# Two mixtures of experts: the first weights of expert 0 on centred sums, the reciprocal deviation multiplied in afterwards

## The diff under test

Expert 0's hidden products no longer take `xn` but `xg`, which is gamma times the centred sums, with beta as a 129th column. VectorE multiplies the results by the reciprocal deviations of the images and adds column 129 to the bias; ScalarE's Silu then reads SBUF. Expert 0 has three banks of PSUM (3, 3 and 2 tiles of the hidden layer) instead of two. Expert 1's first weights come before expert 0's second weights. The logits come behind all of expert 0's first weights. Ln reads the variance in PSUM itself, with epsilon as its bias. One half of `xn` is made by ScalarE. GpSimd copies beta. The last raw convolution is split into its two halves around the variance, and the warming matmuls behind the variance are gone.

```diff
 def mixture(l):                                 # ScalarE
-    act.wait_ge(ve_ready, l + 1)
-    step(act.activation(rs[:, 3, :], rs[:, 0, :], ACT.Ln))
+    act.wait_ge(xc_ready, l + 1)
+    act.activation(xg[l][:, 1, 0:B], xc[:, 1, :], ACT.Copy, scale=gb[:, l, 0, 1:2]).then_inc(xg_ready, 1)
+    act.wait_ge(ln_var, l + 1)
+    act.activation(rs[:, 3, :], bank[7][:, 0:B], ACT.Ln, bias=cst[:, C_EPSX:C_EPSX + 1]).then_inc(log_ready, 1)
+    act.wait_ge(log_ready, l + 1)
     act.activation(rs[:, 1, :], rs[:, 3, :], ACT.Exp, scale=-0.5).then_inc(sd_ready, 1)
+    act.wait_ge(xr_ready, l + 1)
+    act.activation(xn[:, 1, :], xc[:, 1, :], ACT.Identity, bias=gb[:, l, 1, 1:2],
+                   scale=gb[:, l, 0, 1:2]).then_inc(xn_ready, 1)
...
     table("silu_and_others")
-    for e in range(E):
+    for i, (_, lo, hi) in enumerate(XG_BANKS):
+        act.wait_ge(zr_ready, 3 * l + i + 1)
+        for ht in range(lo, hi):
+            ins = act.activation(h_t[:, 0, ht, :], h_t[:, 0, ht, :], ACT.Silu, bias=b1x[:, ht:ht + 1])
+            if ht % 4 == 3:
+                ins.then_inc(z_free, 1)
+    for e in range(1, E):
...
                                                 # TensorE
-    keep_warm(5, 4)
+    if l == 0:
+        pe.wait_ge(raw_ready, TILES - 4)
+        first_conv(3, 0, TILES - 1, [0])
+    else:
+        keep_warm(5, 4)
     pe.wait_ge(ln_sq, l + 1)
     ...
     ins.then_inc(ln_var, 1)
     if l == 0:
-        raw_conv(TILES - 1)
-        keep_warm(5, 6)
-    else:
-        keep_warm(5, 14)
-    pe.wait_ge(xn_ready, l + 1)
+        first_conv(3, 0, TILES - 1, [1]).then_inc(raw_done, 1)
+
+    def first_expert():
+        g = l * E
+        pe.wait_ge(beta_in, NL)
+        pe.wait_ge(xg_ready, 2 * (l + 1))
+        pe.wait_ge(ld_w1[g % SLOTS], 16 * (g // SLOTS + 1))
+        ...
+        for b, lo, hi in XG_BANKS:
+            for ht in range(lo, hi):
+                c = (ht - lo) * (B + 1)
+                for k in range(KD):
+                    ins = mm(bank[b][:, c:c + B + 1], w1r[g % SLOTS][:, k, ht * P:(ht + 1) * P],
+                             xg[l][:, k, :], start=k == 0, stop=k == KD - 1)
+            ins.then_inc(zx_done if lo == 0 else z_done, 1)
...
+    first_expert()
+    pe.wait_ge(xn_ready, 2 * (l + 1))
+    for k in range(KD):
+        ins = mm(bank[7][:, D:D + E], xn[:, k, :], wg[:, l, k, :], start=k == 0, stop=k == KD - 1)
+    ins.then_inc(logits_done, 1)
+    first_weights(1, 0)
+    first_weights(1, 1)
     for e in range(E - 1):
-        first_weights(e, 0)
-        ...
-        first_weights(e, 1)
+        if e > 1:
+            first_weights(e, 0)
+            first_weights(e, 1)
         second_weights(e)
...
                                                 # VectorE
     dv.tensor_tensor(xn, xc, xc, ALU.mult).then_inc(ln_sq, 1)
+    dv.tensor_scalar(xg[l][:, 0, 0:B], xc[:, 0, :], gb[:, l, 0, 0:1], None, ALU.mult).then_inc(xg_ready, 1)
+    dv.wait_ge(log_ready, l + 1)
...
+    def scale_hidden(i, done, count):
+        b, lo, hi = XG_BANKS[i]
+        dv.wait_ge(done, count)
+        v = bank[b][:, 0:(hi - lo) * (B + 1)].rearrange("p (t n) -> p t n", n=B + 1)
+        dv.tensor_tensor(b1x[:, lo:hi].unsqueeze(2), v[:, :, B:B + 1],
+                         b1[:, l, lo:hi].unsqueeze(2), ALU.add)
+        dv.tensor_tensor(h_t[:, 0, lo:hi, :], v[:, :, 0:B], spread(rs[:, 2, :], 1, [P, hi - lo, B]),
+                         ALU.mult).then_inc(zr_ready, 1)
+
+    scale_hidden(0, zx_done, l + 1)
     dv.wait_ge(logits_done, l + 1)
     ...
     dv.tensor_scalar(gcol[:, 0:1], gcol[:, 1:2], -1.0, None, ALU.mult).then_inc(negmax_ready, 1)
+    scale_hidden(1, z_done, 2 * E * l + 1)
+    scale_hidden(2, z_done, 2 * E * l + 2)
```

More of the change, by code:

```diff
@@ L51 @@
 C_EPS = C_TRI + E * E
-C_HALF = C_EPS + 1
+C_EPSX = C_EPS + 1
+C_HALF = C_EPSX + 1
 C_END = C_HALF + 2 * TILE_IMGS
@@ L89, in constant_table @@
     t[:, C_EPS] = EPS
+    t[:, C_EPSX] = EPS * PIX * PIX
     t[:, C_LN:C_LN + P] = 1.0 / D
@@ L219, in build_program @@
         gate7 = in_st(B)
+        b1x = in_st(HT)
+        xg = [v[:, 0:KD * (B + 1)].rearrange("p (k b) -> p k b", k=KD) for v in (xc2[:], sq[:])]
+        XG_BANKS = ((0, 0, 3), (1, 3, 6), (6, 6, HT))
         ffn = sb("ffn", [P, KD, B])
@@ L245, in build_program @@
         pool_ready, xn_ready = sem("pool_ready"), sem("xn_ready")
+        xc_ready, xg_ready, beta_in, log_ready, xr_ready, zx_done, zr_ready = (
+            sem(n) for n in ("xc_ready", "xg_ready", "beta_in", "log_ready", "xr_ready", "zx_done", "zr_ready"))
         ln_mean, ln_sq, ln_var, ve_ready, sd_ready = (sem(n) for n in ("ln_mean", "ln_sq", "ln_var", "ve_ready", "sd_ready"))
@@ L370, in pool_add @@
                 po.tensor_tensor(v, v, zc[:, t % 2, m, :].rearrange("p (h n) -> p h n", h=2), ALU.add).then_inc(pool_added, 1)
+            po.wait_ge(ld_cst, 16)
+            for l in range(NL):
+                po.tensor_copy(xg[l][:, :, B:B + 1], gb[:, l, 1, :].unsqueeze(2)).then_inc(beta_in, 1)
             l5, l6 = TILES - 3, TILES - 2
@@ L724, in raw_conv, with first_conv @@
                 first_conv(t % 4, 0, t).then_inc(raw_done, 1)
-            def first_conv(b, n, t):
-                for k in range(KD):
+            def first_conv(b, n, t, ks=range(KD)):
+                for k in ks:
                     for h in range(2):
@@ L752, in mixture @@
                 if l == 0:
-                    raw_conv(TILES - 1)
-                    keep_warm(5, 6)
-                else:
-                    keep_warm(5, 14)
-                if l == 0:
-                    pe.wait_ge(ld_cst, 16)
-                pe.wait_ge(xn_ready, l + 1)
+                    first_conv(3, 0, TILES - 1, [1]).then_inc(raw_done, 1)
[4 more added lines that the diff above has]
+                    pe.wait_ge(ld_w1[g % SLOTS], 16 * (g // SLOTS + 1))
+                    if l == 0:
+                        pe.wait_ge(raw_ready, TILES - 2)
+                    else:
+                        pe.wait_ge(z_free, 2 * (g - 2) + 2)
+                    for b, lo, hi in XG_BANKS:
[5 more added lines that the diff above has]
+                        ins.then_inc(zx_done if lo == 0 else z_done, 1)
                 def first_weights(e, b):
@@ L765, in first_weights @@
                     if g < 2:
-                        pe.wait_ge(raw_ready, TILES)
+                        pe.wait_ge(raw_ready, TILES - 1 + b)
                     else:
@@ L810, in last_expert @@
                     ins.then_inc(y_done, 1)
-                for e in range(E - 1):
-                    first_weights(e, 0)
[L814 to L817, removed]
-                    first_weights(e, 1)
+                first_expert()
[5 more added lines that the diff above has]
+                first_weights(1, 1)
+                for e in range(E - 1):
+                    if e > 1:
+                        first_weights(e, 0)
+                        first_weights(e, 1)
                     second_weights(e)
@@ L1072, in mixture @@
                 dv.wait_ge(ln_mean, l + 1)
-                step(dv.tensor_tensor(xc, pool, spread(bank[4][:, 0:B], 1, [P, KD, B]), ALU.subtract))
+                dv.tensor_tensor(xc, pool, spread(bank[4][:, 0:B], 1, [P, KD, B]), ALU.subtract).then_inc(xc_ready, 1)
+                dv.wait_ge(xc_ready, l + 1)
                 dv.tensor_tensor(xn, xc, xc, ALU.mult).then_inc(ln_sq, 1)
-                dv.wait_ge(ln_var, l + 1)
+                dv.tensor_scalar(xg[l][:, 0, 0:B], xc[:, 0, :], gb[:, l, 0, 0:1], None, ALU.mult).then_inc(xg_ready, 1)
+                dv.wait_ge(log_ready, l + 1)
                 dv.tensor_scalar(rs[:, 0, :], bank[7][:, 0:B], EPS * PIX * PIX, None, ALU.add).then_inc(ve_ready, 1)
@@ L1079, in mixture @@
                 refine(step, rs[:, 0, :], rs[:, 1, :], rs[:, 2, :], rs[:, 3, :])
[L1080 to L1084, removed]
+                dv.tensor_tensor(xc, xc, spread(rs[:, 2, :], 1, [P, KD, B]), ALU.mult).then_inc(xr_ready, 1)
+                dv.wait_ge(xr_ready, l + 1)
+                dv.tensor_scalar(xn[:, 0, :], xc[:, 0, :], gb[:, l, 0, 0:1], gb[:, l, 1, 0:1],
+                                 ALU.mult, ALU.add).then_inc(xn_ready, 1)
+                def scale_hidden(i, done, count):
[7 more added lines that the diff above has]
+                scale_hidden(0, zx_done, l + 1)
                 lg, ex, w, rank, sel = (gate[:, i, :] for i in (0, 1, 2, 3, 4))
                 dv.wait_ge(logits_done, l + 1)
-                step(dv.tensor_tensor(lg, bank[6][:, 0:E], bg[:, l, :], ALU.add))
+                step(dv.tensor_tensor(lg, bank[7][:, D:D + E], bg[:, l, :], ALU.add))
                 step(dv.tensor_reduce(gcol[:, 1:2], lg, AX_X, ALU.max))
                 dv.tensor_scalar(gcol[:, 0:1], gcol[:, 1:2], -1.0, None, ALU.mult).then_inc(negmax_ready, 1)
+                scale_hidden(1, z_done, 2 * E * l + 1)
+                scale_hidden(2, z_done, 2 * E * l + 2)
                 lj, le = spread(lg, 1, [P, E, E]), spread(lg, 2, [P, E, E])
```

## What the kernel has to compute

```python
x_pool = x.mean(axis=(2, 3))
mu = x_pool.mean(-1, keepdims=True)
var = x_pool.var(-1, keepdims=True)
x_norm = (x_pool - mu) / jnp.sqrt(var + EPS) * gamma + beta
logits = x_norm @ wg.T + bg
top_vals, top_idx = jax.lax.top_k(logits, 2)
gate_w = softmax(top_vals)                      # 2 of 8 experts
h = silu(einsum('bd,ehd->beh', x_norm, w1) + b1)   # hidden 1024
expert_out = einsum('beh,edh->bed', h, w2) + b2
ffn_out = einsum('bed,be->bd', expert_out, combine)
return x + ffn_out[:, :, None, None]
```

## Baseline

| | us |
|---|---|
| median of 3 runs (555.88 to 557.87) | 557.8 |
| the profiled execution: its time | 557.97 |
| the profiled execution: its span | 555.8 |
| PE (matmul) busy | 499.6 (90%) |
| VectorE (DVE) busy | 347.5 (63%) |
| ScalarE (ACT) busy | 348.7 (63%) |

### One profiled run, no edit

One profiled execution on the slowest core, in us unless ns is written; L12 is line 12 of the kernel. 1 busy time (PEld: TensorE's weight loads), 2 busy tenths in 40 slices (PEclk: granted clock), 3 DMA queues, 4 the chain that ended last, 5 costly groups with the idle time before them and its releaser, 6 DMA issues. The chain is left out here.

```text
span 555.8 us, 17960 instructions
## 1 busy us (share of the span) xinstructions
PE 499.6 (90%) x7888; PEld 373.0 (67%) x7888; DVE 347.5 (63%) x544; ACT 348.7 (63%) x642; POOL 34.3 (6%) x51
## 2 busy tenths in 40 slices
PE   3889999899999999999999999989898989988870
PEld 1379999899987775666666756667666666665650
DVE  5830002310029667766767677667879989999877
ACT  1233333333347888787877887876858869788643
POOL 0000000000000000000000000000010220312523
PEclk9999999999999999999999999999999999999975
DMA  8999986476000000000000000000000211102223
GB/s 341 415 420 390 349 310 264 152 274 256 1 2 3 4 4 1 2 4 2 2 2 3 4 1 4 2 3 2 2 3 4 77 40 40 61 20 77 78 75 151
DMA packets 12267, 53.45 MB, mean 96 GB/s; under 512 B 1176, under 2 KB 1432, under 8 KB 8096
## 3 DMA queue, kind: packets, MB, share of 16 engines
q1 hardware_dynamic: 12048, 52.19, 24.5%
q10 hardware_dynamic: 144, 0.13, 0.1%
HBM read 43.93 MB, written 8.39 MB: 94 GB/s over the span
## 5 line engine op out<-in xcount | busy, mean ns | idle before, releaser
L934 PEld LDWEIGHTS psum<-s_src,g_sb 128*64 128x64 f32 x2560 | 79.8, 138 | 31.8 <-issue 23.4
L1209 DVE TENSOR_TENSOR st<-arena 128x576 f32<-128x576 f32 x128 | 90.8, 751 | 0.8
L934 PE MATMUL psum<-s_src,g_sb 128*64 128x64 f32 x2560 | 88.7, 224 | 0.0
L911 PE MATMUL psum<-c2w,out 64*64 64x320 f32 x1024 | 85.1, 442 | 0.8 <-DVE arena L1290 0.8
L512 ACT ACTIVATE g_sb<-psum 128x640 f32<-128x640 f32 x128 | 83.3, 709 | 1.0 <-PE psum L911 0.9
L426 ACT ACTIVATE s_src<-psum,cst 128x128 f32<-128x128 f32 x128 | 36.5, 370 | 68.6 <-PE psum L772 68.5
L504 ACT ACTIVATE s_src<-psum 128x1152 f32<-128x1152 f32 x64 | 72.0, 1125 | 11.7 <-PE psum L890 11.7
L885 PEld LDWEIGHTS psum<-cst,st 128*128 128x128 f32 x512 | 55.0, 141 | 29.3 <-issue 23.1
L885 PE MATMUL psum<-cst,st 128*128 128x128 f32 x512 | 70.3, 280 | 3.4 <-issue 2.2
L772 PE MATMUL psum<-st,arena 128*128 128x128 f32 x512 | 60.5, 276 | 0.2 <-issue 0.2
L772 PEld LDWEIGHTS psum<-st,arena 128*128 128x128 f32 x512 | 59.4, 192 | 1.4 <-issue 0.5
(11 more groups left out here) (150 smaller groups left out, 624.2 us busy)
## 6 DMA issues: line engine op xcount, KB each, us to landing
arena<-in_w SPq DMA_DIRECT2D x32, 1024.0 KB, 7.9
x<-in_x SPq DMA_DIRECT2D x16, 512.0 KB, 9.9
out_y<-x SPq DMA_DIRECT2D x15, 512.0 KB, 3.1
c2w<-in_c2w SPq DMA_DIRECT2D x1, 640.0 KB
cst<-in_consts SPq DMA_DIRECT2D x1, 546.5 KB, 16.0
out_y<-x SPq DMA_DIRECT2D x2, 256.0 KB, 2.6
offw<-in_offw SPq DMA_DIRECT2D x2, 144.0 KB
c3w<-in_c3w SPq DMA_DIRECT2D x2, 128.0 KB
```

What stands on the lines that cost most here:

```text
L911: ins = mm(bank[(3, 6)[i] + h][tap * CB:(tap + 1) * CB, 0:GW], out1[r, c:c + PIX], c2w[r, l, tap, :], start=True, stop=True)
L934: ins = mm(bank[5][h * CB:(h + 1) * CB, c:c + PIX], g_sb[:, n % 2, i, h, j * CB:(j + 1) * CB], s_src[:, n % 2, chunk, i * PIX:(i + 1) * PI ...
L1209: dv.tensor_tensor(st[:, 2 * (n % 2) + h, :].rearrange("p (k a b) -> p k a b", k=TAPS, a=IMG_H), spread(hats[:, w % 4, h, q, 1], 3, full), ...
```

## A guess before measuring

The prediction took TensorE to bound the mixtures, so its time without useful work counts. It took 4.7 us (second mixture) and 3.9 us (first) off 557.8 us, giving 549.2 us, range 546.8 to 552.6.

## On the chip

Change in run time: -0.75%.

| | us |
|---|---|
| before, median of 12 runs (555.62 to 557.96) | 556.51 |
| changed, median of 12 runs (551.23 to 555.71) | 552.75 |
| ratio | 0.9925, 95% interval 0.9909 to 0.9942 |
| profiled execution of the changed kernel: its time / its span | 551.53 / 549.5 |

The change makes the kernel 0.75% faster, 4.2 us by the ratio. Forecast were 549.2 us, 8.6 us less than the 557.8 us of the three runs known then; the median lies 0.15 us above the upper end of the range. Taken from the twelve-run median of before, 556.51 us, the same 8.6 us would have given 547.9 us.

What follows compares the result with a forecast made beforehand.

Steps and rivals of the forecast that it cites:

- What bounds the mixtures: Inside both mixtures: TensorE is the bound, busy 40.00 of 40.00 us in the middle of the second.
- Expert 0 on the centred sums fills the 3.2 us: Second mixture: expert 0 starts right behind the variance, filling about 3.2 us until then spent mostly on warming matmuls.
- expert 1's first weights fill the 1.64 us wait for ScalarE: Both mixtures: about 3.7 us of needed work put before expert 0's second weights fills TensorE's 1.64 us wait.
- The Silus come in time: Second mixture: first Silu at 102.4 us, before expert 0's second weights at about 103.6.
- Weights and constants don't hold it up: First mixture: weights take 2.5 us for 1 MB, constants landed at 26.0, so expert 0 starts at about 29.5.
- The remaining 395 us shift as a whole: Behind the mixtures: nothing waits for an outside time, so the whole 4.7 and 3.9 us gain is kept.
- The feared fall of the clock: Mixtures: without warming matmuls a wait lowers the granted clock, experts run at half speed, about 562 us; chance of slower 0.03.

## Review

### Why the prediction was half right

The main cause of the outcome: the change gained 8.7 us in the two mixtures, as forecast, and gave 3.3 us back within 25 us behind them, because it has 96 TensorE instructions fewer. That moved two fetches of TensorE's instructions into the first two offset convolutions of the bottlenecks, rows of 144 short matmuls, and TensorE stopped inside of them for 1.40 and 1.67 us. With 24 small unused matmuls put into idle time at the very start of the changed kernel, and nothing else altered, the ratio to the kernel before went from 0.9925 to 0.9855 (549.18 against 558.15 us), a gain of 8.1 us, and the two stops were gone. That the number of instructions decides is shown by this; that TensorE waits for the fetched instructions is inferred from the times of the fetches.

- **What bounds the mixtures: right.** The prediction took TensorE for the bound, and the time in which it did nothing useful for time on the path. The mixtures ended at 152.06 us instead of 160.75.
- **Expert 0 on the centred sums fills the 3.2 us, and expert 1's first weights fill the 1.64 us wait for ScalarE: right as a pair.** The forecast sum of 4.7 us for the second mixture and 3.9 us for the first was 8.6, the traces show 8.7: 5.1 and 3.6 us. That the two misses cancel is luck; 3.2 and 1.64 also make 4.8, not 4.7. Separately the two parts are not additive. With the old kernel's expert 0 and only expert 1's first weights moved ahead of expert 0's second weights, the bottlenecks started 3.43 us earlier and the kernel took 554.22 us, ratio 0.9927, as much as the whole change. With expert 0 on the centred sums but expert 1's first weights left where they were, the mixtures ended 1.8 us later than before the change, and the kernel took 565.14 us, ratio 1.0122: the Silus depend on the logits, so TensorE waited 3.67 us per mixture behind the first weights instead of ahead of them, and ran the next 16 matmuls in 5.38 us instead of 3.69.
- **The Silus come in time: right, with nothing to spare.** They started at 98.31 us, and the second weights at 99.73, just as expert 1's first weights ended. Where TensorE did wait for them, with the order as before, the second weights started 1.43 us after the first Silu; here it was 1.42 us.
- **Weights and constants don't hold it up: right.** Expert 0 started at 29.86 us where 29.5 was forecast; the 0.4 us were there before the mixture began (its mean product started at 26.45 against 26.00).
- **"The remaining 395 us shift as a whole": wrong, and this is the step that failed.** From the first to the third offset convolution TensorE took 22.32 us instead of 19.03. The step took a stretch with unchanged instructions for one with unchanged time. The number of instructions ahead of it had changed, and with it where in the stretch each 16 KB of instructions ends. In the trace of before, fetches had started at 156.96, 164.92 and 168.63 us, the last two 0.1 and 0.3 us before a convolution ended: 96 instructions less were enough to pull them well inside. Both directions were tried. Padding the changed kernel removes the breaks. Taking 24 warming matmuls from the old one makes its first convolution break after 134 of 144 matmuls, for 1.80 us; this kernel (563.85 us) also lost clock, so its time sizes nothing.
- **The feared fall of the clock: not in the change, but real.** In the changed kernel the granted clock stays at 1.00 in the mixtures, since no such wait is left. Where an altered kernel left TensorE idle for 3.2 to 3.7 us in the second mixture, the granted clock was 0.50 to 0.53 right behind.
- **The starting point was high.** The forecast was taken off 557.8 us, the median of three runs; twelve runs have 556.51 us. So the 0.15 us by which the result lies outside the range makes the forecast look better than it was: in gain, 8.6 us were forecast and 4.2 us measured.
- **What of the difference stays open.** The two profiled executions lie 6.4 us apart in span, the ratio says 4.2. Of the 6.4 us, 1.0 comes at the tail, where the old kernel's profiled execution spent 19.9 us at half clock and the new one's 14.1. That the clock is the reason isn't shown: the kernel with expert 1's weights moved alone had 18.7 us at half clock in that tail and lost 1.0 us there against the old one. The twelve runs of the changed kernel reach from 551.23 to 555.71 us at mean clocks of 0.976 to 0.987. Where the clock was lost in those that weren't traced isn't known.

The packets of TensorE's instruction queue have 16,384 bytes each, 63 in every trace. Within the experts none of them left a gap of over 0.2 us between weight loads. In rows of short matmuls they did: TensorE stopped for 1.40, 1.67 and 1.62 us in the changed kernel, and for 1.69 us in the one before. The Trainium skill, page "Runtime: NRT & Kernel Launch", section "Instruction fetch mechanics", says that instructions are refilled in blocks of 16 KiB, 256 instructions, over a DMA queue of the sequencer's own, and that the cost of crossing a block is mostly hidden. The packets' size agrees. That the cost is hidden holds within the experts and not in these rows, where the measurement decides.

With expert 1's first weights left behind expert 0's second weights, the granted clock was 0.50 for 3.4 us from 105.95 us, behind the 3.67 us wait, and then 1.00 again while the experts ran; 0.50 is the level of 1.2 GHz and 1.00 that of 2.4 GHz. The Trainium skill, page "TensorE: Matmul & The Clock Gate", section "What's actually happening", says that the clock gate has these two levels, that the lower one is the default, and that activity releases it. The records agree.

### What to carry to other kernels

When independent work is moved into a wait, follow the next dependent step too: here starting expert 0 early lost time by itself (ratio 1.0122), moving expert 1's first weights ahead won 0.7% by itself, and both together won 8.7 us where they act. And when a change alters the number of instructions on an engine that runs long rows of very short instructions later, look at the instruction queue's packets in the trace ahead of those rows; a few unused instructions placed in idle time, or a few fewer, move the fetches, and cost nothing to try. A gain that is seen whole where it was made and is gone 20 us later is found by comparing the starts of the same operation along both traces.

### What the runs showed of the hardware

TensorE goes through the 288 instructions of an offset convolution in 2.04 us when nothing stops it. Where a 16 KB fetch started well inside one of the first two convolutions, TensorE stopped 0.6 to 1.1 us after the fetch's start and went on 1.4 to 1.6 us after the packet's end. That is the case in five stops in three kernels with 96 instructions fewer; in the changed kernel a fetch of 1.00 us began at 155.21, with the stop at 156.00 and work again at 157.60, and one of 1.19 us began at 160.00, with the stop at 160.79 and work again at 162.69. Where the fetch started together with the convolution, at 350.48 in the changed kernel, the gap between weight loads was only 0.62 us, again up to 1.4 us after the packet's end. A slower row hides it: no fetch within the experts, where 32 matmuls take 3.7 us, left a gap of over 0.2 us.

A wait of 3.22 us where the warming matmuls of the second mixture had been, and waits of 3.67 us for the Silus, were followed by 6.8 and 3.4 us at half the granted clock. The waits of 1.64 us in the old kernel were not, nor the stops of 1.40 and 1.67 us in the changed one; the stop of 1.80 us in the kernel without 24 warming matmuls was, by 3.4 us.
